# Second attention: value chunks of batch 1 made ahead of batch 0's stage, and chunks of batch 0 in two PSUM banks

**Profiler page.** How to read it: one execution, slowest core, us unless ns; L and a number is a source line. 1 busy time by engine, 2 the same in 40 slices (tenths; PEclk the granted TensorE clock), 3 DMA queues, 4 the chain that set the end, 5 groups by cost and what they waited for, 6 DMA issues and landing times.

```text
span 1061.9 us, 17631 instructions
## 1 busy us (share of the span) xinstructions
PE 976.3 (92%) x6073; PEld 695.7 (66%) x6073; DVE 413.5 (39%) x949; ACT 280.0 (26%) x682; POOL 279.4 (26%) x326
## 2 busy tenths in 40 slices
PE   5998999999999999999999969999999998639895
PEld 2654344377777777777777757777777776438774
DVE  4756533411111111111111145678777875551221
ACT  1222001111221221221211214555555555301100
POOL 2210277021111111111111365334433500002322
PEclk8998999999999999999999998999999998659998
DMA  9959333289999999999999842231223105016890
GB/s 264 290 169 377 141 118 112 69 284 351 342 348 349 343 347 343 346 347 355 340 343 346 283 112 85 58 100 53 69 78 100 52 19 181 18 34 216 285 325 18
DMA packets 75690, 223.27 MB, mean 210 GB/s; under 512 B 11377, under 2 KB 15813, under 8 KB 75136
## 3 DMA queue, kind: packets, MB, share of 16 engines
q1 hardware_dynamic: 48908, 163.98, 45.5%
q0 software_dynamic: 13696, 35.43, 10.7%
q10 hardware_dynamic: 13044, 23.31, 6.2%
HBM read 187.99 MB, written 37.56 MB: 212 GB/s over the span
## 4 chain that ended last, share of the span: by engine, by line
PE 66%; DMA 8%; POOL 8%; issue 7%; DVE 6%; ACT 2%; SPq 0%; POOLq 0%; DVEq 0%; ACTq 0%
PE ps L964 21%; PE ps L974 18%; PE ps L1026 6%; PE ps L893 6%; PE ps L1085 4%; POOL area_t L674 3%; DMA area_w<-in_ctxT 3%; PE ps L1104 3%; DMA area_h<-x3rows,outcur 2%; PE ps L1111 2%; POOL clo_odd L691 2%; PE ps L1012 2%; PE ps L993 1%; DMA area_q<-in_ctxT 1%; DMA out<-area_h,outcur 1%
## 5 line engine op out<-in xcount | busy, mean ns | idle before, releaser
L964 PE MATMUL ps<-area_t,area_w 128*128 128x128 f32 (+1 forms) x2160 | 251.3, 278 | 6.0 <-DVE area_t L1415 6.0
L964 PEld LDWEIGHTS ps<-area_t,area_w 128*128 128x128 f32 (+1 forms) x2160 | 246.5, 185 | 7.0 <-issue 7.0
L974 PE MATMUL ps<-area_w,area_t 128*128 128x512 f32 (+1 forms) x480 | 219.5, 593 | 0.0
L1415 DVE COPY area_t<-ps 128x512 f32<-128x512 f32 x84 | 58.0, 690 | 351.6 <-PE ps L893 351.6
L630 POOL DMA_INDIRECT area_t<-xrows,idcur x72 | 68.1, 946 | 349.2 <-DVE idcur L1417 325.2
L974 PEld LDWEIGHTS ps<-area_w,area_t 128*128 128x128 f32 (+1 forms) x480 | 85.1, 191 | 76.6 <-issue 76.5
L751 ACT ACTIVATE area_t<-ps 128x256 f32<-128x256 f32 x80 | 30.7, 384 | 200.0 <-PE ps L964 200.0
L757 ACT ACTIVATE area_t<-ps 128x512 f32<-128x512 f32 x70 | 41.8, 597 | 156.1 <-PE ps L974 156.1
L1026 PE MATMUL ps<-area_h,area_s 128*128 128x448 f32 (+1 forms) x192 | 77.0, 557 | 0.3 <-DVE lg L1496 0.3
L893 PEld LDWEIGHTS ps<-ident,area_t 128*128 128x128 f32 x336 | 42.0, 141 | 48.9 <-issue 47.3
L829 ACT ACTIVATE area_h<-ps,nmax 112x375 f32<-112x375 f32 x128 | 71.8, 574 | 0.0
(11 more groups left out here) (237 smaller groups left out, 1192.0 us busy)
## 6 DMA issues: line engine op xcount, KB each, us to landing
area_w<-in_w SPq DMA_DIRECT2D x70, 704.0 KB, 6.0
area_w<-in_w SPq DMA_DIRECT2D x70, 512.0 KB, 4.8
yrows<-area_t ACTq DMA_DIRECT2D x70, 256.0 KB, 5.9
area_w<-in_w2l SPq DMA_DIRECT2D x70, 192.0 KB, 6.1
yrows<-zeros SPq DMA_DIRECT2D x1, 10752.0 KB, 36.4
area_w<-in_ctxT SPq DMA_DIRECT2D x12, 750.0 KB, 13.2
area_w<-in_gate SPq DMA_DIRECT2D x10, 704.0 KB, 5.2
area_w<-in_up SPq DMA_DIRECT2D x10, 704.0 KB, 6.4
```

The lines of the kernel that those rows point to most:

```text
L964: last = pe.matmul(bank[(2, 6)[n] + z][0:w, j * P:(j + 1) * P], w1[:, z, n, c * I + c0:c * I + c0 + w], xgT[:, z, c * P:(c + 1) * P], star ...
L974: last = pe.matmul(bank[4 + z], hT[0:w, z, j * P:(j + 1) * P], rhs, start=(j == 0), stop=(j == 2))
L1415: dve.tensor_copy(xgT[:, z, :], bank[z]).then_inc(L.s.xT_ready, 1)
```

**Old kernel.**

| what | value |
|---|---|
| time, median of 3 runs | 1068.46 us (1067.6 to 1077.15) |
| the profiled execution's own time | 1063.65 us |
| its span | 1061.9 us |
| TensorE (PE) busy | 976.3 us, 92% of the span |
| VectorE (DVE) busy | 413.5 us, 39% |
| ScalarE (ACT) busy | 280.0 us, 26% |
| GpSimd (POOL) busy | 279.4 us, 26% |
| granted TensorE clock, mean | 0.956 of full speed |

**Task.**

```python
x = x + L0_xattn(layernorm(x), ctx, mask)
x = x + L0_ffn(layernorm(x), ...)
x = x + L1_xattn(layernorm(x), ctx, wq, bq, wkv, bkv, wp, bp)
x = x + L1_ffn(layernorm(x), ...)

def L1_xattn(x, cond, ...):
    q = qdq(x) @ qdq(wq).T + bq
    k, v = split(cond @ wkv.T + bkv)
    attn = softmax(q k^T / sqrt(32))
    return qdq(attn v) @ qdq(wp).T + bp
```

**Modification.** Batch 0's chunks and queries get a function of their own (before_first on TensorE, first_chunks on ScalarE). Key chunks of batch 0 go to bank 7 and its value chunks to bank 6; a chunk waits only for the copy of the last chunk in its own bank. The three value chunks of batch 1 follow there, in banks 7, 6 and 1, ahead of batch 0's queries; the last key chunk of batch 0 goes to bank 6, right behind the queries. The stage of b = 0 then has batch 1's key chunks but no value chunks.

```diff
+            def first_chunks():
+                for n in range(MC):
+                    key_chunk(0, n)
+                    value_chunk(0, n, at=6)
+                value_chunk(1, 0)
+                value_chunk(1, 1, at=6)
+                value_chunk(1, 2, at=1)
+                key_chunk(0, MC, at=6)
...
-                if following and n < MC:
+                if following and n < MC and b > 0:
                     value_chunk(b + 1, n)
...
-            for b in range(-1, B + 1):
+            first_chunks()
+            for b in range(B + 1):
...
-            def value_chunk(b, n):
+            def value_chunk(b, n, at=7):
                 for k in range(DC):
                     for m, (x, w) in enumerate(((chi[b % 2], whi), (clo[b % 2], whi), (chi[b % 2], wlo))):
-                        last = pe.matmul(bank[7][0:MP, :], x[:, k, n * MP:(n + 1) * MP], w[:, k, D:2 * D],
+                        last = pe.matmul(bank[at][0:MP, :], x[:, k, n * MP:(n + 1) * MP], w[:, k, D:2 * D],
...
+            def before_first():
+
+                pe.wait_ge(s.clo_ready, DC)
+                for n in range(MC):
+                    if n:
+                        pe.wait_ge(s.k_copied, n)
+                    key_chunk(0, n)
+                    if n:
+                        pe.wait_ge(s.v_copied, n)
+                    value_chunk(0, n, at=6)
+                pe.wait_ge(s.clo_ready, 2 * DC)
+                pe.wait_ge(s.k_copied, MC)
+                value_chunk(1, 0)
+                pe.wait_ge(s.v_copied, MC)
+                value_chunk(1, 1, at=6)
+                pe.wait_ge(s.tiles_turned, 1)
+                value_chunk(1, 2, at=1)
+                pe.wait_ge(s.v_copied, MC + 1)
+                turn_queries(0)
+                queries(0)
+                pe.wait_ge(s.v_copied, MC + 2)
+                key_chunk(0, MC, at=6)
+                scores(0, 0)
...
             def batch(b):
...
-                if following:
+                if following and past:
                     pe.wait_ge(s.k_copied, DC * (b + 1) + 1)
                     value_chunk(b + 1, 0)
...
-            for b in range(-1, B + 1):
+            before_first()
+            for b in range(B + 1):
                 batch(b)
```

More of the change, by code:

```diff
@@ L812, in _, with key_chunk @@
             act.nop().then_inc(s.tiles_through, 1)
-            def key_chunk(b, n):
+            def key_chunk(b, n, at=7):
                 act.wait_ge(s.k_ps, DC * b + n + 1)
-                act.activation(kh[:, n, :], bank[7][:, 0:M], ACT.Identity, bias=bk[:, n:n + 1]).then_inc(s.k_copied, 1)
-            def value_chunk(b, n):
+                act.activation(kh[:, n, :], bank[at][:, 0:M], ACT.Identity, bias=bk[:, n:n + 1]).then_inc(s.k_copied, 1)
+            def value_chunk(b, n, at=7):
                 act.wait_ge(s.v_ps, MC * b + n + 1)
-                act.activation(vv[:, b % 2, n, :], bank[7][0:MP, :], ACT.Copy).then_inc(s.v_copied, 1)
+                act.activation(vv[:, b % 2, n, :], bank[at][0:MP, :], ACT.Copy).then_inc(s.v_copied, 1)
+            def first_chunks():
[6 more added lines that the diff above has]
+                key_chunk(0, MC, at=6)
             def exps(b, n, pair):
@@ L1099, in _, with key_chunk, value_chunk @@
             tiles(L0)
-            def key_chunk(b, n):
+            def key_chunk(b, n, at=7):
                 for k in range(DC):
                     for m, (x, w) in enumerate(((chi[b % 2], whi), (clo[b % 2], whi), (chi[b % 2], wlo))):
-                        last = pe.matmul(bank[7][:, 0:ME], w[:, k, n * P:(n + 1) * P], x[:, k, :],
+                        last = pe.matmul(bank[at][:, 0:ME], w[:, k, n * P:(n + 1) * P], x[:, k, :],
                                          start=(k + m == 0), stop=(k == DC - 1 and m == PARTS - 1))
                 last.then_inc(s.k_ps, 1)
-            def value_chunk(b, n):
+            def value_chunk(b, n, at=7):
                 for k in range(DC):
                     for m, (x, w) in enumerate(((chi[b % 2], whi), (clo[b % 2], whi), (chi[b % 2], wlo))):
-                        last = pe.matmul(bank[7][0:MP, :], x[:, k, n * MP:(n + 1) * MP], w[:, k, D:2 * D],
+                        last = pe.matmul(bank[at][0:MP, :], x[:, k, n * MP:(n + 1) * MP], w[:, k, D:2 * D],
                                          start=(k + m == 0), stop=(k == DC - 1 and m == PARTS - 1))
@@ L1186, in batch @@
                     pe.wait_ge(s.clo_ready, DC * (b + 2))
-                    if b >= 0:
-                        pe.wait_ge(s.k_copied, DC * (b + 1))
+                    pe.wait_ge(s.k_copied, DC * (b + 1))
                     if b >= 2:
@@ L1199, in batch @@
                 if inside:
+                    if not past:
+                        pe.wait_ge(s.v_copied, 2 * MC)
                     turn(b, 0, 0)
@@ L1204, in batch @@
                 if following:
-                    pe.wait_ge(s.v_copied, MC * (b + 1) + 1)
+                    if past:
+                        pe.wait_ge(s.v_copied, MC * (b + 1) + 1)
+                    else:
+                        pe.wait_ge(s.k_copied, DC + 1)
                     key_chunk(b + 1, 1)
@@ L1227, in batch @@
                 if following:
-                    pe.wait_ge(s.v_copied, MC * (b + 1) + 2)
                     if past:
+                        pe.wait_ge(s.v_copied, MC * (b + 1) + 2)
                         pe.wait_ge(s.out_taken, b)
+                    else:
+                        pe.wait_ge(s.k_copied, DC + 2)
                     key_chunk(b + 1, 2)
@@ L1239, in batch @@
                 if following:
-                    pe.wait_ge(s.v_copied, MC * (b + 1) + 3)
+                    if past:
+                        pe.wait_ge(s.v_copied, MC * (b + 1) + 3)
+                    else:
+                        pe.wait_ge(s.k_copied, DC + 3)
                     turn_queries(b + 1)
```

**Estimate beforehand.** TensorE was taken to set the time where the change acts. Gains of 2.5 us ahead of batch 0's stage and 7.1 us in it sum to 9.6 us; 9.2 us was taken off, giving 1059.3 us, range 1055.0 to 1064.0 us.

**Effect.** The kernel now needs 1.1% less time.

The changed kernel took 1056.08 us, median of four runs (1054.49 to 1058.98), against 1068.03 us for the kernel before (1066.64 to 1077.15). The ratio is 0.9893, 95% interval 0.9849 to 0.9936: faster by 12 us, by the interval 6.8 to 16.1 us. The profiled execution took 1054.49 us.

What follows compares the result with a forecast made beforehand.

Steps and rivals of the forecast that it cites:

- the 9.6 us that my terms add up to: Over both stages: 2.5 us from batch 0's last key chunk ending sooner plus 7.1 us from batch 0's stage.
- TensorE bounds batch 0's stage and idles ahead of it: TensorE busy 29.09 of 30.00 us in batch 0's stage, 16.25 of 25.00 us before it, where chunks share bank 7.
- batch 0's first six chunks, in two banks, would take about their busy time: Ahead of batch 0's queries: the six chunks run from 611.3 to 627.6 us with two banks in turn.
- TensorE would not rest ahead of the moved chunks: After batch 0's six chunks: batch 1's low part is ready at 628.0 us, and the moved chunks run to about 637 us.
- the queries would start about 1.2 us later: Batch 0's queries follow the moved chunks at about 637 us; their quantised rows are ready at 635.7 us.
- the clock would be full for the queries and the last key chunk: Before batch 0's stage: last key chunk takes about 2.1 us instead of 3.81 us, and the queries shrink alike.
- where I had 2.5 us: Stage ahead of batch 0's: its last key chunk ends near 641.3 us instead of 643.84 us.
- not 7.1 us: Gain claimed for batch 0's stage: 9.1 us of TensorE work moved out, less 2 us given back.
- I gave back 2 us: In batch 0's stage: 2 us deducted because scores wait for exponentials and VectorE's rows of batch 1 must come earlier.
- later batches only shift: Batches after the first stages: they move earlier, with no gain of their own in the sum.
- The likeliest case: Whole kernel: time within 1% of the kernel before, chance 0.72.
- The slower ending: Moved chunks at low clock take about 16.5 us, first queries some 9 us later, time about 1071 us; slower chance 0.06.

**Why the prediction was right in its direction and too large in its traced terms.**

The main cause of the gain: three value chunks of batch 1 left batch 0's stage, in which TensorE was busy 29.3 of 30.2 us, and filled time in the stage ahead of it (batch 0's own chunks and queries), in which TensorE waited 5.0 us for batch 0's quantised rows. The two stages together shrank from 62.7 to 55.5 us in the first trace of the changed kernel, and to 57.9 us in a second one. Both parts of the change are needed. With the two banks alone the two stages took 61.8 us and the time was 1.0007 of that before (0.9962 to 1.0052); with the move alone, in one bank, 64.5 us and 1.005 (1.0002 to 1.0098). Against these stand 0.9893 and, repeated, 0.9882 (0.982 to 0.9943) for the change. The second bank makes the room: batch 0's six chunks end 14.8 us after the first instead of 19.5 us, while the rows come at 24.4 us in either kernel.

I forecast 1059.3 us, 1055.0 to 1064.0 us; measured were 1056.08 us, and 12 us less than before where I took off 9.2 us. The direction was right; that the number came so near is in part luck, because the traces show 7.2 and 4.8 us of the 9.6 us that my terms add up to, and the rest of the measured 12 us is in no term. Point by point:

- That TensorE bounds batch 0's stage and idles ahead of it held. Why it idles I had wrong: I put it down to the copies out of the one bank. They are 3.4 us of its waits in the kernel before; the wait for the rows is 5.0 us, and with the two banks alone it grew to 9.8 us.
- That batch 0's first six chunks, in two banks, would take about their busy time, 16.3 us, was a little long: 14.8 us.
- That TensorE would not rest ahead of the moved chunks, that these would run at full clock, and that the queries would start about 1.2 us later, held only in part. TensorE first waited 1.9 us for the low part of batch 1, the clock over that stretch was 0.81, the chunks took 10.17 us, and the queries began 26.7 us after the first chunk, 2.2 us later than in the kernel before. In the second trace the chunks took 8.63 us after the same wait and the queries began at 25.2 us, 0.7 us later. With the wait filled by further matmuls the chunks also took 8.63 us, so the fill is not shown to be what kept the clock.
- That the clock would be full for the queries and the last key chunk held: 1.00 instead of 0.54, the chunk 2.13 us instead of 3.81 us. Keeping only the clock up, by idle matmuls in the kernel before, won 1.7 us in its trace where the change won 7.2 us.
- So the stage ahead of batch 0's gave 1.4 us in one trace and 2.9 us in the other, where I had 2.5 us.
- Batch 0's stage gave 5.8 us and 1.9 us, not 7.1 us. The step that failed is the size of a term: of the 9.1 us of moved work I gave back 2 us, for scores that wait for exponentials and for VectorE's rows of batch 1, which I had simply come earlier. 3.3 us came back in the first trace: TensorE waited 2.18 us for those rows and 1.3 us for exponentials. In the tighter stage VectorE's additions of expert results run beside GpSimd's subtractions and take 3.88 us instead of 2.39 us. With those subtractions left out they took 2.31 us, the wait was 0.85 us, and the stage took 23.1 us instead of 24.4 us. In the second trace 7.2 us came back: the wait for the rows was 2.21 us, and the clock fell over it, so that the work behind it took 9.1 us instead of 6.2 us. That the clock would fall there was in no term.
- That later batches only shift held: 213.5 us before, 212.9 and 213.5 us in two traces of the changed kernel.

The Trainium skill, "SBUF — State Buffer", section "Who interferes with whom", says that a VectorE instruction with two SBUF inputs contends with a GpSimd instruction that reads SBUF. By that rule the additions and the subtractions get in each other's way, and the trace agrees: both grew when they overlapped, 2.39 to 3.88 us and 3.80 to 5.16 us. Leaving the subtractions out also lets GpSimd end earlier, so that run does not prove the overlap alone to be the cause.

The likeliest case was a change within 1%; the measured ratio of 0.9893 lies just beyond, and its interval spans both. The slower ending, with the moved chunks at the low clock throughout, did not come.

What stays open: the traces show 7.2 and 4.8 us, the two comparisons 12 and 9.8 us between medians (intervals from 6.8 and from 6.1 us). The trace of the kernel before is of an execution of 1063.65 us, 4.4 us under its median, so what a median execution of it loses further was not seen. The 3.2 us that the first two traces differ behind the attention are not shown to be part of the gain: a second trace of the changed kernel has 174.6 us there, the kernel before 174.4 us.

**What to carry to other kernels.**

Work moved into idle time pays only if it fits before the event that ends that time: measure the room first, and make it (here by a second bank) before moving. When a stage loses work on its bounding engine, look which engine's result it will wait for next, and what that engine will now run beside. A single pair of traces shows where a stage gained; a second trace of the same kernel shows which of the other differences are scatter. Before a fill is credited with a clock that holds, look whether executions without it hold it too.

**What the hardware showed unexpectedly.**

- Whether the clock falls after a short wait differs between executions of one program. After the same wait of 1.9 us the moved chunks took 10.17 us in one trace of the changed kernel, and the stage ahead of batch 0's ran at 0.95; in the other they took 8.63 us, that stage ran at 1.00, and the clock fell over the wait of 2.2 us for batch 1's rows instead (0.67 from 664 to 672 us). The Trainium skill, "TensorE: Matmul & The Clock Gate", section "What's actually happening", says of the matmuls at the low level with which a kernel begins that their number varies from run to run of one kernel. The two traces show such a difference in the middle of a kernel.
- VectorE's four scalings of the queries, 1.08 us alone, took 2.15 us when GpSimd's bias addition of 1.31 us began at the same moment (with the wait ahead of the moved chunks filled), and 2.13 us beside 1.29 us in the second trace of the changed kernel: a step that came 1.2 us earlier gave most of it back.
